# A decoder layer's self-attention values, projected with tokens on the output partitions

### What does this kernel compute?

```python
x = x + attn(layernorm(x))           # the change acts here
x = x + xattn(layernorm(x), ctx)
x = x + ffn(layernorm(x))

def attn(h, Wq, Wk, Wv, Wo):         # h (256, 256)
    q = (h @ Wq).reshape(B, S, 16, 128)
    k = (h @ Wk).reshape(B, S, 4, 128)
    v = (h @ Wv).reshape(B, S, 4, 128)       # Wv (256, 512)
    # blocks of 64 queries against 128 keys, band mask
    probs = softmax(mask(q @ k.T / 128))
    return (probs @ v) @ Wo
```

### What was edited?

The values are projected with the tokens' half of XT as the stationary operand and the 512 columns of Wv moving, so a result has tokens on its partitions at once. The events `ak` 2, `ak` 3, `vt` 0 and `vt` 1 become `av` 0 and `av` 1. The copy of VT is gone, and the two copies into V (all rows, and the half that goes to the third tile) stay. The front list has 13 events in place of 15, with 12 products spread over them as before.

```diff
-FRONT = [(("ak", 0), 0), (("ak", 1), 1), (("aq", 0), 1), (("aq", 1), 1), (("ak", 2), 1), (("ak", 3), 2), (("vt", 0), 1), (("vt", 1), 0),
+FRONT = [(("ak", 0), 0), (("ak", 1), 1), (("aq", 0), 1), (("aq", 1), 1), (("av", 0), 1), (("av", 1), 3),
          (("aq", 2), 1), (("aq", 3), 2), (("aq", 4), 1), (("kind",), 0), (("aq", 5), 1), (("aq", 6), 0), (("aq", 7), 0)]
...
 # TensorE
-                    pe.wait_ge(load_k if k < 2 else load_v, 16)
+                    pe.wait_ge(load_k, 16)
                     for u in range(2):
-                        mm = project(dst[:, u * S:(u + 1) * S], wk if k < 2 else wv, 2 * (k % 2) + u)
+                        mm = project(dst[:, u * S:(u + 1) * S], wk, 2 * k + u)
...
-                elif kind_ == "vt":
+                elif kind_ == "av":
                     t = arg[0]
-                    wait_all_read(pe, [("ak", 2), ("ak", 3)])
-                    for g in range(HKV):
-                        mm = pe.transpose(dst[:, g * P:(g + 1) * P], VT[:, g, t * P:(t + 1) * P], ident[:, :])
+                    pe.wait_ge(load_v, 16)
+                    for f in range(FT):
+                        mm = pe.matmul(dst, XT[:, f, t * P:(t + 1) * P], wv[:, f, :], start=(f == 0), stop=(f == FT - 1))
                     mm.then_inc(done, 1)
...
 # VectorE
-                    dve.tensor_copy((KT if k < 2 else VT)[:, 2 * (k % 2):2 * (k % 2) + 2, :],
-                                    src.rearrange("p (h n) -> p h n", h=2)).then_inc(done, 1)
-                elif kind_ == "vt":
+                    dve.tensor_copy(KT[:, 2 * k:2 * k + 2, :], src.rearrange("p (h n) -> p h n", h=2)).then_inc(done, 1)
+                elif kind_ == "av":
```

More of the change, by code:

```diff
@@ L251 @@
 MISC3 = dict.fromkeys(("mx", "mpost", "xT", "q", "qx", "otr", "atr", "oproj", "cT"), (4, 5, 7))
-BANKS = [MISC1 | dict.fromkeys(("xt", "ak", "aq", "vt", "v"), (4, 5)) | {"s": (0, 1), "t": (2, 3)},
+BANKS = [MISC1 | dict.fromkeys(("xt", "ak", "aq", "av", "v"), (4, 5)) | {"s": (0, 1), "t": (2, 3)},
          MISC1 | {"v": (4,), "o": (5,), "s": (0, 1), "t": (2, 3), "mx": (0, 1, 2, 3)},
@@ L340, in decoder_layer @@
             wq = ks23_wq[:, 0:FT * HQ * HD].rearrange("p (f n) -> p f n", f=FT)
-            wv_vt = ks23_wq[:, FT * HQ * HD:FT * HQ * HD + FT * HKV * HD + HKV * S]
+            wv_vt = ks23_wq[:, FT * HQ * HD:FT * HQ * HD + FT * HKV * HD + FT * HKV * HD]
             wv = wv_vt[:, 0:FT * HKV * HD].rearrange("p (f n) -> p f n", f=FT)
-            VT = wv_vt[:, FT * HKV * HD:].rearrange("p (h n) -> p h n", h=HKV)
             kw = wv_vt[:, 0:KW_RING * FT * 2 * P].rearrange("p (r f n) -> p r f n", r=KW_RING, f=FT)
@@ L626, in _ @@
                     if i == 0:
-                        wait_all_read(pe, [("vt", 0), ("vt", 1)])
+                        wait_all_read(pe, [("av", 0), ("av", 1)])
                     wait_read(pe, "t", i)
```

### Where does the old version spend its time?

How to read it: one execution, slowest core, us unless ns; L and a number is a source line. 1 busy time by engine, 2 the same in 40 slices (tenths; PEclk the granted TensorE clock), 3 DMA queues, 4 the chain that set the end, 5 groups by cost and what they waited for, 6 DMA issues and landing times.

```text
span 294.4 us, 5616 instructions; the slowest of 8 cores (286.9 to 294.4 us)
## 1 busy us (share of the span) xinstructions
PE 238.8 (81%) x2252; PEld 174.0 (59%) x2252; DVE 160.3 (54%) x368; ACT 137.6 (47%) x268; POOL 60.9 (21%) x71
## 2 busy tenths in 40 slices
PE   1399999996889668682989989988799946999792
PEld 0166665676777455331555756655467625999792
DVE  4023346429852653986769799887811032463733
ACT  0222233477942334442585665673478712664420
POOL 5002030150410220230390050060000000055900
PEclk9999999999999999865799999997889975899799
DMA  5898930000007999992600400430030000007001
GB/s 146 219 300 283 311 90 1 1 0 2 0 6 125 133 131 132 133 131 75 159 0 2 110 2 2 117 102 0 3 109 4 2 0 2 0 0 216 0 2 36
DMA packets 18776, 22.73 MB, mean 77 GB/s; under 512 B 2395, under 2 KB 15388, under 8 KB 18750
## 3 DMA queue, kind: packets, MB, share of 16 engines
q1 hardware_dynamic: 18750, 22.37, 34.3%
HBM read 16.24 MB, written 0.26 MB: 56 GB/s over the span
## 4 chain that ended last, share of the span: by engine, by line
PE 57%; DVE 22%; issue 6%; DMA 5%; ACT 4%; POOL 3%; SPq 1%; DVEq 0%; ACTq 0%
PE psum L740 9%; PE psum L661 8%; PE psum L722 7%; PE psum L554 7%; PE psum L704 6%; PE psum L559 6%; PE psum L641 4%; DVE xmax L1090 4%; DVE copied L1094 3%; DMA ks_made<-in_L_xattn_v_b 3%; PE psum L631 2%; DMA w<-in_L_ffn_Wd 2%; DVE PA L1007 2%; DVE ks_wq L1052 1%; DVE attn L1120 1%
## 5 line engine op out<-in xcount | busy, mean ns | idle before, releaser
L902 ACT ACTIVATE PX<-psum 128x1024 f32<-128x1024 f32 (+1 forms) x52 | 53.3, 1024 | 28.8 <-PE psum L722 28.2
L1090 DVE TENSOR_REDUCE xmax<-psum 128x1 f32<-128x448 f32 (+1 forms) x104 | 53.2, 555 | 17.4 <-PE psum L704 17.0
L740 PE MATMUL psum<-PX,Vc 128*17 128x128 f32 (+1 forms) x896 | 36.4, 286 | 1.0 <-ACT PX L902 0.5
L1240 POOL TENSOR_TENSOR w3p<-w,w3p 128x1536 fp32r<-128x1536 f32 x8 | 28.3, 3548 | 36.8 <-ACT w3p L920 36.5
L661 PE MATMUL psum<-ks_made 128*128 128x512 f32 (+2 forms) x56 | 26.5, 632 | 5.6 <-DMA ks_made<-in_L_xattn_v_b 5.1
L554 PE MATMUL psum<-XT,w3p 128*128 128x256 f32 x192 | 27.8, 307 | 1.0 <-issue 1.0
L554 PEld LDWEIGHTS psum<-XT,w3p 128*128 128x128 f32 x192 | 26.9, 217 | 1.4 <-issue 1.4
L740 PEld LDWEIGHTS psum<-PX,Vc 128*17 128x17 f32 (+1 forms) x896 | 20.7, 99 | 11.1 <-issue 6.9
L704 PE MATMUL psum<-ks_wq,QS 112*128 112x448 bf16 x64 | 20.7, 368 | 4.3 <-DVE xmax L1090 4.2
L704 PE MATMUL psum<-ks_made,QS 112*128 112x448 bf16 x64 | 19.4, 371 | 3.8 <-DVE xmax L1090 2.8
L722 PE MATMUL psum<-QS,ks_made 114*128 114x128 bf16 (+1 forms) x208 | 17.7, 233 | 2.3 <-DMA QS<-mT 2.3
(11 more groups left out here) (153 smaller groups left out, 366.9 us busy)
## 6 DMA issues: line engine op xcount, KB each, us to landing
ks_made<-kp SPq DMA_DIRECT2D x14, 200.1 KB, 8.5
ks_wq<-kp SPq DMA_DIRECT2D x14, 200.1 KB, 18.0
ks_wq<-in_L_attn_Wq SPq DMA_DIRECT2D x4, 512.0 KB, 8.4
wo<-in_L_attn_Wo SPq DMA_DIRECT2D x1, 2048.0 KB, 13.5
w<-in_L_ffn_Wg SPq DMA_DIRECT2D x8, 256.0 KB, 3.1
w<-in_L_ffn_Wu SPq DMA_DIRECT2D x8, 256.0 KB, 3.8
w<-in_L_ffn_Wd SPq DMA_DIRECT2D x8, 256.0 KB, 4.7
ctxk<-in_ctx SPq DMA_DIRECT2D x1, 768.0 KB, 10.9
```

Source lines behind the costliest of these rows:

```text
L740: mm = pe.matmul(OBv[32 * r:32 * r + VW, v // (MIX + 1), gg * P:(gg + 1) * P], Vc[0:kn, v, HH * half + h, :], PX[0:kn, s % XP_RING, gg, r ...
L902: act.activation(PX[0:kn, s % XP_RING, :, :], psum[0:kn, b:b + 2, :], ACT.Exp, scale=float(XD) ** -0.5).then_inc(done, 1)
L1090: dve.tensor_reduce(xmax[:, ph, h, c:c + 1], src[:, 0:MAX_CHUNKS[c][1]], X_AXIS, ALU.max).then_inc(done, 1)
L1240: pool.tensor_tensor(w3p[:, ex % W_RING, 1, :, :, :], w3[:, ex % W_RAW, :, :, :], w3p[:, ex % W_RING, 0, :, :, :].bitcast(F32), ALU.subtra ...
```

### How long did it take before?

| | us |
|---|---|
| measured time, median of 2 (294.53 to 295.74) | 295.13 |
| the profiled execution's own time | 296.15 |
| its span, slowest core (cores 286.9 to 294.4) | 294.4 |
| TensorE (PE) busy | 238.8 |
| VectorE (DVE) busy | 160.3 |
| ScalarE (ACT) busy | 137.6 |
| GpSimd (POOL) busy | 60.9 |

### What did the forecast say?

TensorE, almost gapless from 17 to 65 us, was taken as the bound. Transposes (-0.87), bank stall (+1.2) and root wait (-0.9) summed to about -0.6 us of 295.1, giving 294.5 us, range 292.3 to 297.0.

### Did it help?

Slower: a run takes 3.3% more time than it did.

The kernel after the change takes 304.56 us (median of 11 runs, 302.97 to 307.52), against 294.96 us before (10 runs); the ratio is 1.0327, with a 95% interval from 1.029 to 1.0364. That is 9.6 us lost, above the whole predicted range. The profiled execution took 303.31 us, and that of before 296.15. Its cores' spans are 294.6 to 301.4 us, where they were 286.9 to 294.4 (medians 297.6 and 290.1). Ratios and intervals leave out the executions in which one die of the chip was slowed, while medians keep them, so a ratio is not exactly the quotient of two medians.

A forecast was written before the change was run, and what follows sets the result against it.

The forecast's parts named there:

- The matmuls cost the same, and the transposes' 0.87 us go: Value projection on TensorE: two old events against two new, 3.46 us each; eight transposes go, saving 0.87 us.
- A bank stall ahead of the last product, 1.2 us: Front stage: back-to-back key transposes 0 and 1 hold the last product until the first's split frees its bank; 1.2 us lost.
- The wait for the second root mostly goes, 0.9 us won: Scale step waiting for the second root moves behind the first scores; of TensorE's 1.12 us wait, about 0.9 us is won.
- the sum: Net of transposes, bank stall and root wait: -0.87 + 1.2 - 0.9, about -0.6 us of 295.1.
- The extra group in the loop finds room, with the key loads done before they are needed: Attention loop: one more context-key group should fit, key loads finishing in time, later stages untouched; no size given.
- A group later is a small step: Attention loop: context keys' chain one group later, at worst lengthening steps by one step's split and scale; no separate size.
- The way to the other side, "near 297 us": Strongest adverse case: later context keys lengthen the loop's steps, paced by VectorE; with the bank stall, time ends near 297 us.

### Why was the prediction wrong?

The prediction was 294.5 us, in a range of 292.3 to 297.0; the kernel took 304.56 us, against 294.96 before.

The main cause is not the projection but the list that it stands in. The front list hands out one group of the context keys' finishing steps behind each event, and two events fewer make those groups later. The last group ends in the loads that copy 5.6 MB of split keys, and these loads started at 95.5 us in place of 86.7 (medians of the cores). They keep the DMA engines full for some 50 us, so the last of them landed at 143 to 150 us and not at 136 to 139. The row of maxima, which is issued at about 136 us and which cross-attention's first scores need, landed with it, 8 to 10 us after its issue in place of 2 to 3. On core 0, compared before and after, the first scores started 7.6 us later and the span was 7.2 us longer. With the new projection kept and only the groups put back, the kernel took 295.95 us, a ratio of 1.0013 to before; with the old projection kept and only the groups made late, it took 306.18 us, a ratio of 1.0388. A smaller part of the loss arises earlier. With the groups late, TensorE waits 1.46, 1.74 and 1.55 us at three places ahead of the first output projection, where with the groups in their old places the first wait is absent, the second 1.12 us and the third 0.16. Five kernels have late groups, with eight cores each; on 19 of these 40 core traces the granted clock fell to 0.50 for 3 to 4 us within 1 us of the end of the last of these waits, and on none of the 16 others. With only the groups made late, the row was itself issued 3.6 us later than with the groups put back; after the change it was 0.8 us later than before (medians of the cores).

- *The matmuls cost the same, and the transposes' 0.87 us go.* Right in its sizes: a new event takes as long as a context product of the same shape, and the transposes are gone from the trace. That this saving reached the end is not shown: with the groups back in place the ratio was 1.0013, from 0.9969 to 1.0057, and 0.87 us of 295 would be 0.997.
- *A bank stall ahead of the last product, 1.2 us.* It was there, with 1.46 us on all eight cores. It is there as well with the old projection and late groups, and gone with the new projection and the groups put back.
- *The wait for the second root mostly goes, 0.9 us won.* It did not. The last square that the root needs stands on ScalarE behind more of the groups' work and starts at 64.03 us in place of 62.46 (core 0), and the wait grew from 1.12 to 1.74 us. Up to the first output projection the kernel lost 1.2 us (73.5 against 72.3, medians of the cores), where the sum had a gain of 0.6.
- *The extra group in the loop finds room, with the key loads done before they are needed.* This is the step that failed. It was a sentence without a number. The profile before had the numbers for it: 28 loads of 200 KB, the DMA engines at nine tenths in every slice from 96 to 132 us, at 131 to 133 GB/s, the row issued at about 136 us, and the last load landed at 136.2 to 138.6 us. There was no slack at all. The prediction named neither the end of the loads nor what is issued behind the last of them.
- *A group later is a small step.* A group costs what its new place costs. The last split went behind ScalarE's copy of a step whose transposes stand behind 3.69 us of output projection, and came 8.0 us late, where the one ahead of it came 4.0 us late. With the last group alone moved back by one step the loads started at 91.8 us and the kernel took 300.60 us, beside 294.89 for before, so neither the last step nor the earlier groups alone are the whole delay.
- *The way to the other side, "near 297 us".* It named the key groups, but looked for the price in VectorE's steps of the loop. The price was in DMA, 40 us later.

That the row waits for the loads in flight and not for its place in SyncE's queue was tested. Sent from ScalarE's own queue it took 8.3 to 10.2 us all the same, and the kernel 307.09 us. With seven of the 28 loads issued behind it, it took 1.8 us on all cores. The Trainium skill's page "DMA: Bandwidth & Descriptors", section "Issuing engines are not separate DMA queues", says that DMAs of all issuing engines run on the same 16 DMA engines and interleave; the trace agrees in so far as the row on a queue of its own did not land ahead of the other queue's loads. The same page, section "Queues, rings and completion order", says that the increment of a transfer's semaphore lands only after every earlier write of that DMA engine, across its queues. The trace agrees: on all eight cores the row on its own queue landed within 0.1 us of the issue of the first transfer that had to wait for all key loads. On one core that issue was at 147.97 us, and the scores that waited for the row began at 148.19. Whether the row's bytes came late or only its signal, no run here shows.

The medians of the time differ by 9.6 us and the two profiled executions by 7.2 (303.31 and 296.15 us), since the one lies 1.25 us below its kernel's median and the other 1.2 us above. What the traces account for is the 7.2. With the row's wait gone the kernel still took 302.65 us, where the mechanism promised under 299: of the 6.4 us by which the first scores came earlier, about 3 went to waits for the deferred loads before the second row. The rest was not followed, and stays open. Why the clock fell on some cores and not on others, with the same three waits, is open too.

### What carries over to other kernels?

Where one list places the work of all engines, an event taken out moves everything that is placed by counting events; compare the two orders, and follow each thing that moved to the transfer that it ends in. Ask of every long run of transfers when it ends, not only when its first piece is needed, and what small transfer is issued near that end: a row of 4 KB kept TensorE waiting for 8 to 10 us here. And a change that simplifies should first be tried with the old places held by empty events, so that its own price can be seen.

### What was not expected of the hardware?

A 4 KB transfer on a DMA queue of its own, with nothing ahead of it there, took 8.3 to 10.2 us while some 1 MB of another queue's transfers was in flight (an estimate: 8 us at 125 GB/s), and 1.8 us with none in flight.

The granted clock fell to 0.50, the lower of its two levels (1.2 GHz), for 3 to 4 us within 1 us of the end of a wait of 1.55 us, on 19 of the 40 core traces that have this wait. In the hole at the row, core 0 after the change, the clock fell when TensorE did nothing from 132 to 134 us (0.60 in that stretch) and stood at 0.50 from there to 152 us, 5.5 us past the start of the scores. Before the change it was at 0.50 from 136 to 144 us as well, and over the 20 us from the first scores on the mean clock was 0.85 before and 0.84 after, so the longer hole cost little more by the clock.

One chip granted 0.81 to 0.88 between 25 and 35 us, where TensorE works in fp32 without a gap, in four different kernels. In the profiles of before, of after and of the kernel with the last loads behind the row it was 1.00 there.
